# Self attention scores that contract over 32, 64 or 128 partitions, filling two banks in turns

**Trace summary.** The page is one execution under the profiler, slowest core; times in us unless marked ns, Lnnn a source line. Parts: engine busy times, 40 slices in busy tenths (PEclk is TensorE's granted clock), DMA queues, the critical chain, the costliest instruction groups (busy, mean ns, idle before and its releaser), DMA issues.

```text
span 1247.5 us, 26896 instructions
## 1 busy us (share of the span) xinstructions
PE 1141.2 (91%) x8452; PEld 952.8 (76%) x8452; DVE 1032.5 (83%) x3175; ACT 804.2 (64%) x1982; POOL 461.4 (37%) x710
## 2 busy tenths in 40 slices
PE   3758699999998999989998999989998999999797
PEld 2446588888887888878887888878887888877685
DVE  0299999999997999979998799979998799999410
ACT  1244577686867677666766767666767668685542
POOL 2022225344342525235342524334252433534133
PEclk8878899999999999999998999989999999999798
DMA  3042000000101010010101000010101001000000
GB/s 107 24 195 103 5 25 6 8 26 5 29 4 30 2 29 5 9 27 5 29 2 31 4 22 11 6 30 1 32 2 30 5 6 28 5 6 5 1 5 4
DMA packets 23712, 28.33 MB, mean 23 GB/s; under 512 B 14488, under 2 KB 20352, under 8 KB 23296
## 3 DMA queue, kind: packets, MB, share of 16 engines
q1 hardware_dynamic: 22240, 16.63, 5.1%
q10 hardware_dynamic: 1312, 9.73, 1.9%
HBM read 20.83 MB, written 1.84 MB: 18 GB/s over the span
## 4 chain that ended last, share of the span: by engine, by line
PE 60%; DVE 16%; ACT 11%; issue 9%; POOL 2%; SPq 1%; DMA 1%; DVEq 0%; POOLq 0%; ACTq 0%
PE y_ps L829 17%; PE g L763 12%; PE s_ps L763 7%; PE z_ps L763 6%; DVE topn L645 6%; DVE left L653 6%; PE z_ps L841 5%; PE t_ps L815 5%; ACT hid L460 2%; PE g L799 2%; ACT L579 2%; ACT L576 2%; ACT e_all L424 1%; PE g L841 1%; DVE ln_st L683 1%
## 5 line engine op out<-in xcount | busy, mean ns | idle before, releaser
L653 DVE MATCH_REPLACE8 left<-topn,left 128x375 f32<-128x375 f32 x672 | 353.3, 533 | 0.0
L645 DVE MAX8 topn<-left 128x8 f32<-128x375 f32 x672 | 344.4, 540 | 3.8
L328 POOL TENSOR_TENSOR e_all<-e_all,e_left 128x375 f32<-128x375 f32 x224 | 216.5, 988 | 126.1 <-ACT e_left L416 126.1
L829 PE MATMUL y_ps<-ew_s,hid 128*112 128x256 f32 x1024 | 240.3, 385 | 0.0
L399 ACT ACTIVATE pT<-t_ps 125x384 f32<-125x384 f32 x224 | 112.7, 503 | 160.4 <-PE t_ps L815 158.9
L829 PEld LDWEIGHTS y_ps<-ew_s,hid 128*112 128x112 f32 x1024 | 177.0, 179 | 39.6 <-issue 5.2
L639 DVE MAX8 top<-s_ps 128x8 f32<-128x375 f32 x224 | 117.3, 549 | 67.7 <-PE s_ps L763 63.1
L763 PE MATMUL s_ps<-kT,qd 128*128 128x375 f32 x448 | 166.1, 494 | 3.8 <-DMA qd<-attT 3.8
L321 POOL TENSOR_TENSOR nmax<-top,minus_one 128x2 f32<-128x2 f32 x112 | 21.4, 191 | 400.4 <-DVE top L639 400.0
L347 POOL TENSOR_TENSOR hid<-hid,gate_bc 128x448 f32<-128x448 f32 x128 | 141.2, 1135 | 28.6 <-ACT gate_bc L399 28.6
L815 PEld LDWEIGHTS t_ps<-ident,e_all 128*125 128x125 f32 x672 | 102.4, 193 | 49.7 <-issue 31.1
(11 more groups left out here) (128 smaller groups left out, 1556.1 us busy)
## 6 DMA issues: line engine op xcount, KB each, us to landing
ew_s<-in_ew ACTq DMA_DIRECT2D x2, 4096.0 KB
ctxT_s<-in_ctxT SPq DMA_DIRECT2D x16, 375.0 KB, 3.6
qd_self<-qk_s SPq DMA_DIRECT2D x128, 14.0 KB, 1.8
qd<-attT SPq DMA_DIRECT2D x128, 14.0 KB, 1.8
x<-in_x SPq DMA_DIRECT2D x16, 112.0 KB, 2.1
x0T<-in_xT SPq DMA_DIRECT2D x16, 112.0 KB, 2.1
out_x<-xo SPq DMA_DIRECT2D x16, 112.0 KB, 1.9
wqkv_s<-in_wqkv SPq DMA_DIRECT2D x1, 768.0 KB, 4.9
```

The source lines that it names most:

```text
L328: nc.gpsimd.tensor_tensor(e_all[p][:, j, :], e_all[p][:, j, :], e_left[:, j, :], ALU.subtract)\
L645: found[j] = step(nc.vector.max(topn[:, j, :], left[p][:, j, :]))
L653: ins = nc.vector.match_replace(left[p][:, j, :], topn[:, j, :], left[p][:, j, :], LOWEST)
L829: last = nc.tensor.matmul(y_ps[0:T, 0:D], hid[:, e, c, :], ew2_s[:, e, c, :], start=False, stop=(e == NE - 1 and c == HC - 1))
```

**Old kernel.**

- timed runs: 1251.04, 1251.7, 1258.05 us; median 1251.7 us
- span of the profiled execution (its own time was not recorded apart from the span): 1247.5 us
- TensorE matmul busy: 1141.2 us (91%)
- TensorE weight load busy: 952.8 us (76%)
- VectorE busy: 1032.5 us (83%)
- ScalarE busy: 804.2 us (64%)
- GpSimd busy: 461.4 us (37%)
- self scores (x448 records): 63.7 us busy, 292 ns mean of one record
- chain that ended last: TensorE 60%, VectorE 16%, ScalarE 11%, issue 9%
- granted TensorE clock, mean: 0.959 of full speed

**Computes.**

```python
qkv = jnp.einsum('btc,oc->bto', x, W_qkv)           # 16 heads of 16
scores = jnp.einsum('bhqd,bhkd->bhqk', q, k) * scale # scale = 16 ** -0.5
scores = jnp.where(mask[None, None], scores, lowest) # |q - k| <= 128: holds for all of 112 tokens
attn = jax.nn.softmax(scores, axis=-1)
out = jnp.einsum('bhqk,bhkd->bhqd', attn, v)
...
x = _layernorm(x + self_attention(x))
x = _layernorm(x + cross_attention(x, ctx))   # top 32 of 375 scores per row
x = _layernorm(x + experts(x))                # top 2 of 8
```

**Modification.** The tiles of a sequence are scored in the order `SELF_ORDER`. A tile holds rows of one or two heads; `rows_of` gives the smallest aligned strip of 32, 64 or 128 partitions that has those heads, and the matmul reads only that strip of both operands. `self_scores` handles two groups at once, one tile into g0, one into g1, and so on, after waiting for both banks. `self_exp` puts each tile's exponentials in its place in `e_self`, so that what follows is in the old order; the transposes of step 2 wait until the last group of scores is drained.

```diff
--- before.py
+++ after.py
@@ -36,11 +36,21 @@
 G0_USES = ["qk", "sc0", "sc2", "pt0", "pt2", "pv", "aoT", "k0", "q", "v01"]
 G1_USES = ["v", "sc1", "sc3", "pt1", "pt3", "ao", "proj", "k1", "x1T", "v2"]
 G2_USES = ["coT", "x2T", "up0", "up2", "up4", "up6"]
+SELF_ORDER = [0, 7, 1, 8, 2, 9, 5, 12, 4, 11, 3, 10, 6, 13]
 Z_USES = ["pv", "co", "wo", "r1", "up1", "up3", "up5", "up7"]
 Y_USES = ["logits", "wT", "wbcA", "wbcB", "y"]
 
 
 FIRST = 3
+
+
+def rows_of(t):
+
+    first, last = P * (t % (len(SELF_ORDER) // DC)), P * (t % (len(SELF_ORDER) // DC)) + P - 1
+    lo, hi = HD * (first // T), HD * (last // T) + HD
+    for size in (QUAD, 2 * QUAD, P):
+        if lo // size == (hi - 1) // size:
+            return slice(size * (lo // size), size * (lo // size) + size)
 
 
 class Seq:
@@ -433,10 +443,9 @@
             def self_exp(A, g):
                 which = f"g{g % 2}"
                 act.wait_ge(nmax_self_ready, A.at(4, g + 1))
-                tiles = range(GROUP * g, min(TILES, GROUP * g + GROUP))
-                for t in tiles:
-                    last = nc.scalar.activation(e_self[:, t, :], banks[which][0][:, T * (t - tiles[0]):T * (t - tiles[0]) + T],
-                                                ACT.Exp, bias=nmax_self[:, t:t + 1])
+                for n, at in enumerate(range(GROUP * g, min(TILES, GROUP * g + GROUP))):
+                    last = nc.scalar.activation(e_self[:, SELF_ORDER[at], :], banks[which][0][:, T * n:T * n + T],
+                                                ACT.Exp, bias=nmax_self[:, at:at + 1])
                 last.then_inc(banks[which][3], 1)
 
             def self_probs_out(A, g):
@@ -783,14 +792,20 @@
 
                 return picks[:, e:e + 1].to_broadcast([PARTS * NE, P])
 
-            def self_scores(A, g):
-                which = f"g{g % 2}"
-                may_fill(pe, which, A, f"sc{g}")
-                for n, t in enumerate(range(GROUP * g, min(TILES, GROUP * g + GROUP))):
-                    c = t // TPC
-                    lhs = qd_self[:, c, :, :].rearrange("p h t -> p (h t)")[:, P * (t % TPC):P * (t % TPC) + P]
-                    last = mm(banks[which][0][:, T * n:T * n + T], [(lhs, qk_s[:, DC + c, :])])
-                last.then_inc(banks[which][2], 1)
+            def self_scores(A, half):
+
+                may_fill(pe, "g0", A, f"sc{2 * half}")
+                may_fill(pe, "g1", A, f"sc{2 * half + 1}")
+                for n in range(GROUP):
+                    for which, at in (("g0", 2 * half * GROUP + n), ("g1", (2 * half + 1) * GROUP + n)):
+                        if at >= TILES:
+                            continue
+                        t = SELF_ORDER[at]
+                        c, rows = t // TPC, rows_of(t)
+                        lhs = qd_self[rows, c, :, :].rearrange("p h t -> p (h t)")[:, P * (t % TPC):P * (t % TPC) + P]
+                        ins = mm(banks[which][0][:, T * n:T * n + T], [(lhs, qk_s[rows, DC + c, :])])
+                        if at in (2 * half * GROUP + GROUP - 1, min(TILES, (2 * half + 2) * GROUP) - 1):
+                            ins.then_inc(banks[which][2], 1)
 
             def self_probs(A, g):
                 which = f"g{g % 2}"
@@ -993,20 +1008,18 @@
                             self_scores(A, 0)
                         if D_:
                             gates(D_, "wbcB")
+                    if s == 1:
+                        if D_:
+                            down(D_, range(2, 3))
                         if A:
                             self_scores(A, 1)
-                    if s == 1:
-                        if D_:
-                            down(D_, range(2, 3))
-                        if A:
-                            self_scores(A, 2)
-                            self_scores(A, 3)
                         if C:
                             is_drained(pe, "z", C, "co")
                             may_fill(pe, "g2", C, "coT")
                             turn(g2, att).then_inc(g2_filled, 1)
                     if s == 2:
                         if A:
+                            is_drained(pe, "g1", A, "sc3")
                             self_probs(A, 0)
                             self_probs(A, 1)
                         if D_:
```

More of the change, by code:

```diff
@@ L995, in iteration @@
                             gates(D_, "wbcB")
-                        if A:
-                            self_scores(A, 1)
                     if s == 1:
@@ L1001, in iteration @@
                         if A:
-                            self_scores(A, 2)
-                            self_scores(A, 3)
+                            self_scores(A, 1)
                         if C:
```

**Effect.** The edit saved 1.2% of the run time.

The changed kernel takes 1235.53 us in the median (1233.51 to 1239.16), the kernel before 1251.72 us. The ratio is 0.9876, with a 95% interval from 0.9842 to 0.9911. A later comparison on another chip gave 0.9858 (0.9841 to 0.9874).

What follows compares the result with a forecast made beforehand. TensorE was taken to set the pace where the change acts. Overlap saving 1.7 us less 0.5 for changes of shape gave 1.2 us per sequence; 14 sequences' worth, 17 us, gave 1235 us, between 1226 and 1250.

Steps and rivals of the forecast that it cites:

- 1.2 us per sequence in 14 sequences: Whole program: net saving of 1.2 us per sequence, counted for 14 sequences because the program's edges count lower, 17 us.
- TensorE sets the pace where the scores stand: Self scores: they stand in TensorE's gapless chain of waits three times per sequence, 3.46 us in all.
- The other wait that was counted as able to take up a saving: VectorE's second wait for cross scores, 0.24 us beside 1.40; together 1.64 us could take up the 1.2.
- reading from different strips overlaps: Score matmuls on TensorE: neighbours reading different partition strips run two at a time; assumed, as no row showed it.
- 1.7 for the overlap: Self scores, per sequence: 24 of 28 records halved by running two at a time, saving 1.7 us.
- 0.5 for changes of shape: TensorE, per sequence: some 0.5 us taken off the saving, by the 0.17 us gap before 24-partition matmuls.
- the scores were to go from 2.14 us to 0.88: First half, two groups of 1.07 us: 8 deep steps of 110 ns, about 0.88 us.
- they were to go from 1.32 us to 0.88: Second half: 2 records after 2 abreast plus tiles 3 and 10 alone, about 0.88 us.
- the new joint waits: Before the transposes: cost little, since ScalarE's last self exponentials end at 566.1 and the transposes come two microseconds later.
- The forecast slower case: All 16 sequences: nothing overlaps, five added changes of shape of 0.2 us each, 1268 us; slower by over 1% 0.08.

**Why the prediction came out right, and where it did not.**

Predicted was 1235 us from 1.2 us per sequence in 14 sequences; measured were 1235.5 us. The kernel is faster because float32 matmuls that read different partition strips and write different PSUM banks run two at a time on TensorE. The runs show it from both sides: with the contraction put back to all 128 partitions, and everything else of the change kept, the kernel took 1.0048 of the time before and its loop lasted 851.15 us, as before; with the strips kept, but one bank filled after the other so that neighbours overlap no more, it took 1.0238. With both it takes 0.9876. The 16 score records of step 0 take 1.17 us with overlap, 1.97 at full height and 2.37 in strips without overlap, where more changes of shape are in the 2.37. Whether different strips would do in one bank was not tried.

The Trainium skill, "TensorEngine Tiling (Array Packing)", Key Properties, says that different tiles execute in parallel; this trace agrees, 1.17 us against 1.97 at full height. The Trainium skill, "TensorE: Matmul & The Clock Gate", "Why this matters for your kernels", says that a single matmul with K=32 takes the same time as with K=128 and that the gain is the concurrency; this trace agrees: in strips without overlap, records of one shape followed each other by 0.11 us, as at full height.

Point by point:

- That TensorE sets the pace where the scores stand was right. VectorE's search for the 32 best waited 1.40 us for TensorE's cross scores in step 3 and still waits 0.88 us, so what TensorE saves there comes through whole: the distance between two of its deliveries, the cross scores of step 1 and of step 3, fell by 0.91 us, from 20.38 to 19.47. The other wait that was counted as able to take up a saving, 0.24 us, stayed at 0.23.
- That reading from different strips overlaps was an assumption. It held for records that also write different banks: busy time per record fell from 142 to 96 ns, with the latency no shorter.
- The saving per sequence was mis-sized: 1.2 us were forecast, 1.7 for the overlap less 0.5 for changes of shape, and 0.91 came. The term that was too small is the 0.5 us: if the 1.7 stands, the changes cost an estimated 1.70 - 0.91 = 0.79 us, about as much in each half. In the first half (the 16 records of step 0) the scores were to go from 2.14 us to 0.88 and went to 1.17, and the transposes behind the gate broadcast that follows went from 0.34 to 0.52 us: 0.84 us came of 1.26. Of the 2.14 us some 0.4 stood at the edges of its two groups already (16 records at 0.11 us make 1.76), and the sum took them as saved. In the second half (the two groups that step 1 fills, tiles 4, 11, 6, 13, 3, 10) they were to go from 1.32 us to 0.88 and went to 1.26. With all 128 partitions in that half alone the distance was 19.54 us, so its strips bring 0.07 us of 0.44. A gap of 0.34 us stands before its 32-partition weight loads, twice the 0.17 us I had priced a change of shape at. Then the shape changes once more, to the 128 partitions of tiles 3 and 10, whose heads cross partition 64: records start 0.21 and 0.19 us apart there (559.74, 559.95 and 560.14 us), and 0.11 us apart where the shape stays. The first half enters without a gap, behind the 24-partition gate broadcasts, which have a gap of 0.17 us in both kernels.
- The Trainium skill, "TensorEngine Tiling (Array Packing)", Key Properties, says that a change of tiling mode drains the engine; the 0.34 us gap, which is absent with 128 partitions, agrees.
- That the new joint waits (for both banks, and for the last scores to be drained) cost little was right in the loop and wrong at the start, which the prediction covered only by counting 14 sequences of 16: in the first sequence nothing hides the waits of 2.90 and 2.33 us for exponentials, and VectorE's first iteration with scores begins 3.84 us later. At the start of the loop, which four sequences of scores precede, the changed kernel was 0.23 us late in this profile; with joint filling and all 128 partitions it was 3.05 us late, and across the profiles of all kernels with joint filling it was -1.5 to 6.5 us.
- So the total agrees better than its terms, and that it came within 1 us is luck. The loop's 12 sequences give 12 x 0.91 = 10.9 us, where 14 x 1.2 = 17 us were forecast. The span fell by 15.8 us: 14.3 in the loop (851.15 to 836.87 us), of which 3.4 at its five jumps from one pass of two sequences to the next, and 1.75 behind it, less 0.2 at the start. The 5 us at the jumps and behind the loop lie where no score record stands. Of the five jumps three were long (over 54.3 us) in the profile before and one in the changed kernel's, and the long ones are those in which TensorE's clock stayed low longest. Whether the overlap makes them rarer was not settled.

The forecast slower case, no overlap and more changes of shape at 1 us per sequence for 1268 us, is what the kernel with strips and one bank after the other did: 1278.8 us. Where its clock held, a sequence's distance grew by 1.10 us (20.38 to 21.48); it lies beyond 1268 us mainly because in 6 of the loop's 12 sequences the granted clock fell as well, for another 1.6 us each.

**What to carry to other kernels.**

A short contraction was worth nothing by itself here; it paid when the neighbour in TensorE's queue read another strip and wrote another bank. So order such matmuls in pairs, count every change of shape (the two of the second half cost 0.37 of the 0.44 us expected there), and put short matmuls next to work of the same height: behind the 24-partition matmuls no gap stood ahead of them. Then read the gain as the distance between two deliveries of the engine that sets the pace, sequence by sequence, since the total mixes it with the start, the loop's jumps and scatter that can be as large.

**What the runs showed of the hardware.**

- Behind narrow matmuls without overlap TensorE's clock fell in the middle of steady work. With 16 float32 records over 32 and 64 partitions one after the other (2.37 us), the granted clock went from 1.00 to 0.61 and 0.54 in the 4 us behind them although TensorE was busy throughout, and a group of four cross scores took 2.39 us instead of 1.26. It happened in 6 of the loop's 12 sequences. The same records in turns, 1.17 us, left the cross scores behind them at 1.26 us, and in the loops of the six other profiles the clock fell at the jumps alone. Whether the missing overlap or the added changes of shape brought it down was not tried.
- After the pause at the jump from one pass of the hardware loop to the next the changed kernel's TensorE runs at the 1.2 GHz level for a while (windows: length, busy us of PE, PEld, DVE, ACT, POOL, granted clock, DMA share, GB/s). Work resumes after some 3.3 us without matmuls, and the clock is 0.50 in one window and 0.74 in the next:

```profile
532.00:534.00 2.00, 0.00 (x0) 0.00 (x0) 1.22 (x5) 0.64 (x3) 0.07 (x1) 1.00 0.03 8
534.00:536.00 2.00, 1.70 (x14) 1.71 (x14) 1.97 (x7) 1.87 (x6) 0.93 (x2) 0.91 0.04 12
536.00:538.00 2.00, 2.00 (x11) 2.00 (x11) 1.90 (x8) 1.15 (x4) 1.23 (x3) 0.50 0.00 0
538.00:540.00 2.00, 2.00 (x15) 2.00 (x15) 2.00 (x7) 0.21 (x1) 0.90 (x5) 0.74 0.11 23
```

The jumps' scatter lies around these windows, between VectorE's maxima of step 6 and those of the next step 1 (23.7 to 25.0 us in the kernel before; from step 3 to step 6 it is 29.6 us every time). What the clock cost, one minus the granted clock times the window, adds up to 0.18 + 1.00 + 0.52 = 1.70 us in this jump, which took 53.24 us. In all 35 jumps of the seven profiles it is either 1.7 us (21 jumps) or 3.4 us (14 jumps), and those 14 are the jumps over 54.3 us. What makes a jump a long one was not tried.
